# Decay matrices of a state-space layer, computed and split in two instructions of four heads instead of one of eight

**Profile.** The page is one execution under the profiler, slowest core; times in us unless marked ns, Lnnn a source line. Parts: engine busy times, 40 slices in busy tenths (PEclk is TensorE's granted clock), DMA queues, the critical chain, the costliest instruction groups (busy, mean ns, idle before and its releaser), DMA issues.

```text
span 3126.6 us, 52841 instructions
## 1 busy us (share of the span) xinstructions
PE 3002.6 (96%) x17668; PEld 1515.1 (48%) x17668; DVE 2398.0 (77%) x4138; ACT 2031.0 (65%) x3579; POOL 342.7 (11%) x406
## 2 busy tenths in 40 slices
PE   6996999999999999999999799999999999999997
PEld 3553445544545454544545344454545454544553
DVE  5663687887878787878878587887878787878876
ACT  2112576776767676767767576777767676767665
POOL 0000011110111111111111011111111111111111
PEclk8998999999999999999999999999999999999999
DMA  4322321212222221212134321212222221212112
GB/s 158 141 102 77 121 91 54 74 57 77 72 80 73 80 73 53 92 40 91 57 107 153 113 85 55 75 62 77 73 80 73 80 79 52 87 55 80 59 53 85
DMA packets 74831, 253.77 MB, mean 81 GB/s; under 512 B 8577, under 2 KB 13953, under 8 KB 73857
## 3 DMA queue, kind: packets, MB, share of 16 engines
q1 hardware_dynamic: 56064, 182.56, 16.9%
q10 hardware_dynamic: 18432, 67.12, 6.5%
HBM read 219.04 MB, written 30.61 MB: 80 GB/s over the span
## 4 chain that ended last, share of the span: by engine, by line
PE 82%; issue 4%; DVE 2%; ACT 1%; DMA 1%; DVEq 0%; POOL 0%; SPq 0%; ACTq 0%; POOLq 0%
PE m_ps L1217 78%; PE m_ps L1254 2%; PE m_ps L1263 2%; DVE m_conv L1015 1%; DVE m_g L1131 0%; PE m_ps L1281 0%; ACT m_dec L798 0%; ACT m_zT L779 0%; DMA stage_w<-in_w_out 0%; DVE m_y L1125 0%; ACT m_dec L804 0%; DVE m_conv L1011 0%; DMA out<-m_acc 0%; ACT L804 0%; DMA m_dec<-la_scratch 0%
## 5 line engine op out<-in xcount | busy, mean ns | idle before, releaser
L1217 PE MATMUL m_ps<-xn_hl,W_hl 128*128 128x512 f16 x4608 | 1056.9, 382 | 47.3 <-ACT m_raw L710 17.4
L1217 PE MATMUL m_ps<-W_hl,m_zT 128*128 128x512 f16 x3072 | 709.9, 381 | 10.1 <-DVE m_zT L1032 8.7
L1217 PEld LDWEIGHTS m_ps<-xn_hl,W_hl 128*128 128x128 f16 x4608 | 444.6, 98 | 530.8 <-issue 62.5
L1217 PE MATMUL m_ps<-W_hl,xn_hl 128*128 128x512 f16 x3072 | 698.7, 379 | 0.0
L1217 PEld LDWEIGHTS m_ps<-W_hl,m_zT 128*128 128x128 f16 x3072 | 301.1, 98 | 377.2 <-DVE m_zT L1032 10.8
L1015 DVE SCALAR_TENSOR_TENSOR m_conv<-m_raw,m_cwg,m_conv 128x512 f32<-128x512 f32 x576 | 433.0, 752 | 22.1
L1217 PEld LDWEIGHTS m_ps<-W_hl,xn_hl 128*128 128x128 f16 x3072 | 295.0, 98 | 319.7
L798 ACT ACTIVATE m_dec<-m_dec,m_rec 128x128 f32<-128x128 f32 x1024 | 316.3, 387 | 14.1 <-DMA m_dec<-la_scratch 13.5
L1085 DVE SCALAR_TENSOR_TENSOR m_acc<-m_ps,m_norms,m_acc 128x512 f32<-128x512 f32 x256 | 191.6, 749 | 138.2 <-PE m_ps L1217 133.9
L964 POOL TENSOR_TENSOR m_wx<-m_dtx,m_rec 128x512 f32<-128x512 f32 x128 | 133.7, 1044 | 1311.3 <-DVE m_dtx L1038 1287.2
L419 PE MATMUL p_ps<-W_hl,xn_hl 128*128 128x512 f16 (+1 forms) x1152 | 213.8, 344 | 15.8 <-DVE W_hl L307 15.4
(11 more groups left out here) (129 smaller groups left out, 3803.8 us busy)
## 6 DMA issues: line engine op xcount, KB each, us to landing
stage_w<-in_w_proj SPq DMA_DIRECT2D x160, 512.0 KB, 3.4
m_dec<-la_scratch ACTq DMA_DIRECT2D x128, 512.0 KB, 3.7
stage_w<-in_w_out SPq DMA_DIRECT2D x64, 512.0 KB, 4.6
p_xrow<-in_x SPq DMA_DIRECT2D x16, 512.0 KB, 4.4
part_scratch<-p_orow SPq DMA_DIRECT2D x16, 512.0 KB, 2.9
m_acc<-part_scratch SPq DMA_DIRECT2D x4, 2048.0 KB, 9.4
out<-m_acc SPq DMA_DIRECT2D x4, 2048.0 KB, 7.3
stage_w<-in_w_base SPq DMA_DIRECT2D x8, 512.0 KB, 3.9
```

The source lines that it names most:

```text
L1217: last = nc.tensor.matmul(out, lhs(a), rhs(b), start=first and n == 0, stop=stop and n == 2)
```

**Starting point.**

| what | value |
|---|---|
| time, median of 3 (range) | 3118.82 us (3118.54 to 3123.98) |
| profiled execution: its time / span of its trace | 3128.38 / 3126.6 us |
| TensorE (PE) busy | 3002.6 us, 96% |
| VectorE (DVE) busy, instructions | 2398.0 us, 77%, 4138 |
| ScalarE (ACT) busy, instructions | 2031.0 us, 65%, 3579 |
| mean granted TensorE clock | 0.985 of full |
| mean of one whole-tile instruction: high half (ACT), product (DVE), low half (DVE) | 1047, 1218, 1220 ns |

**Reference program.**

```python
x = L0_attn_hidden_states
xn = _layernorm(x, axis=-1)
x = x + _L0_attn_ref(xn, ...) + _L0_ffn_ref(xn, ...)

# _L0_attn_ref: 64 heads of 64 in 8 groups, state size 128, convolution of 4 taps
proj = jnp.einsum('bld,pd->blp', hidden_states, in_proj_w)     # gate, x, B, C, dt
xBC = jax.nn.silu(conv)
dt_p = jax.nn.softplus(dt + dt_bias)
dA = jnp.exp(dt_p * A)
def step(state, inp):
    dA_t, dtx_t, B_t, C_t = inp
    state = state * dA_t[..., None, None] + dtx_t[..., None] * B_t[:, :, None, :]
    y_t = jnp.einsum('bhpn,bhn->bhp', state, C_t)
    return (state, y_t)
y = jnp.moveaxis(ys, 0, 1) + x * D[None, None, :, None]
# RMS norm by group, times silu(gate)
out = jnp.einsum('bli,di->bld', yn, out_proj_w)
# _L0_ffn_ref: a dense product plus 8 LoRA experts weighted by sparsemax
```

**Patch.** Exponential, product, high half and low half each become two instructions, of heads 0 to 3 and 4 to 7 (`QUAD` = 4). Each half has its own count on the semaphores, so each next step waits for its half only, and TensorE waits for `g_split` before head 0 and again before head 4. The order of the work on the engines stays. The diff:

```diff
+QUAD = HG // 2
...
             def g_out(k):
 
-                act.wait_ge(g_done, k + 1)
-                at_least(act, intra_done, k)
-                nc.scalar.activation(g16[:, 0], dec[:], ACT.Copy).then_inc(g_high, 1)
+                for x in range(2):
+                    hs = slice(x * QUAD, (x + 1) * QUAD)
+                    act.wait_ge(g_done, 2 * k + x + 1)
+                    at_least(act, intra_done, k)
+                    nc.scalar.activation(g16[:, 0, hs], dec[:, hs], ACT.Copy).then_inc(g_high, 1)
...
             def decay_rows(k):
 
-                at_least(act, g_split, k)
+                at_least(act, g_split, 2 * k)
...
             def decay_exps(k):
 
-                act.wait_ge(gap_done, HG * (k + 1))
-                nc.scalar.activation(dec[:], dec[:], ACT.Exp, scale=-1.0).then_inc(exp_done, 1)
+                for x in range(2):
+                    hs = slice(x * QUAD, (x + 1) * QUAD)
+                    act.wait_ge(gap_done, HG * (k + 1))
+                    nc.scalar.activation(dec[:, hs], dec[:, hs], ACT.Exp, scale=-1.0).then_inc(exp_done, 1)
...
                 dve.wait_ge(cb_masked, k + 1)
-                dve.wait_ge(exp_done, k + 1)
-                nc.vector.tensor_tensor(dec[:], dec[:], p_cb.unsqueeze(1).to_broadcast([P, HG, P]),
-                                        ALU.mult).then_inc(g_done, 1)
+                for x in range(2):
+                    hs = slice(x * QUAD, (x + 1) * QUAD)
+                    dve.wait_ge(exp_done, 2 * k + x + 1)
+                    nc.vector.tensor_tensor(dec[:, hs], dec[:, hs], p_cb.unsqueeze(1).to_broadcast([P, QUAD, P]),
+                                            ALU.mult).then_inc(g_done, 1)
...
-                        dve.wait_ge(g_high, k + 1)
-                        nc.vector.tensor_tensor(g16[:, 1], dec[:], g16[:, 0], ALU.subtract).then_inc(g_split, 1)
+                        for x in range(2):
+                            hs = slice(x * QUAD, (x + 1) * QUAD)
+                            dve.wait_ge(g_high, 2 * k + x + 1)
+                            nc.vector.tensor_tensor(g16[:, 1, hs], dec[:, hs], g16[:, 0, hs], ALU.subtract).then_inc(g_split, 1)
...
                 at_least(pe, misc_evac, k)
-                at_least(pe, g_done, k)
+                at_least(pe, g_done, 2 * k)
...
-                        pe.wait_ge(g_split, k + 1)
                         for h in range(HG):
+                            if h % QUAD == 0:
+                                pe.wait_ge(g_split, 2 * k + h // QUAD + 1)
                             o = slice(h * HD, (h + 1) * HD)
                             last = three(p_y[:, o], lambda x: g16[:, x, h, :], lambda x: dx16[:, x, o], True, True)
```

**After the run.** Run time went down by 0.81%.

The kernel after took 3094.7 us, median of 4 runs (3094.05 to 3099.25), against 3120.4 us for the kernel before (now of 4 runs too, 3118.54 to 3123.98): a ratio of 0.9919, 95% interval 0.9902 to 0.9937, about 26 us or 0.8% faster. The profiled execution took 3094.21 us, its span 3092.4.

A forecast was written before the change was run, and what follows sets the result against it. TensorE, busy for 96% of the span, was taken as the bound. About 3.4 us from the loop heads and 2 us from first chunk and tail, against 1 to 2 us for added waits, led to 3114.5 us, range 3108 to 3122.

The forecast's parts named there:

- Late for a reason in its own issue: At one loop head, VectorE begins 7.18 us late; the prediction took this start as given in timing the halved steps.
- The rival with the wrong sign: Loop head: late starts, 84.6 us in 13, grow with VectorE's program, 5 us; time 3125 us; chance of slower 0.12.
- At most 0.64% is at stake.: TensorE's waits for the low half of the split, 13 times, 20.0 us together, were taken as the most to gain.
- 0.28 us per head from the halves: Loop heads: TensorE starts on the first half, its matmuls done at 1244.04 instead of 1244.32; times 12 about 3.4 us.
- The first chunk and the last step, 2 us: First chunk and tail, where TensorE waits 1.10 us for a split queued behind the product: better pipelining, 2 us in all.
- What 128 more waits in TensorE's stream cost, 1 to 2 us: TensorE's instruction stream: 128 added waits may cost about 1 to 2 us, against the gain.
- ScalarE and VectorE in slack: Each chunk: four more instructions for ScalarE and VectorE, some 0.3 us, fall in slack.

**Why the prediction was wrong.**

Predicted were 3114.5 us, in a range of 3108 to 3122; measured were 3094.7. The prediction looked for its gain in the halved instructions, and nearly all of the gain came from something else that the change moved.

**The main cause.** The change put 17 more instructions ahead of VectorE's loop and so moved the loop's head among the blocks in which instructions come in. At the old place VectorE was idle for 4.8 to 8.0 us at each turn of the loop (the late starts: 84.6 us in 13 turns, 6.5 on average), at the new one for 2.6 to 2.8, and through the convolution and the low split this reached TensorE as 12 waits of 18.9 us in all. With 17 one-column memsets of an unused tile put ahead of the loop in the kernel before, and not one instruction halved, it took 3100.0 us against 3125.93 on the same chip: a ratio of 0.9914, where the whole change gave 0.9919 and, on another chip, 0.9913. (On that other chip the 17 memsets gave 0.9925.) With 111 memsets put into the kernel after, which with its own 17 make 128, the late starts came back (86.2 us in 13) and the time rose to 3113.16 us. With 128 in the kernel before they stayed (86.6 us, 3124.57 us on that chip).

**What the late start is.** At each of the 13 turns the kernel before moved two packets on the instruction queue q14 between VectorE's last instruction of one turn and its first of the next, the kernel after one; so it is in the traces of the other kernels too, two packets wherever the late starts stand and one where they do not. At the bad place VectorE's first instruction comes 1.9 to 2.2 us after the start of the second packet. Over the run, 17 or 64 memsets took the kernel before from 169 packets to 156 and 155, and 111 took the kernel after from 169 to 183: one packet for about every turn of a loop that runs 14 times and turns back 13. So at the bad place a turn needs one block more before the convolution can start, and pays 3.9 us for it on average (6.5 against 2.6 us idle; 7.18 against 2.62 at one head). That the first few instructions of the loop end one block and the convolution begins in the next fits all of these runs, but it is inferred: the exact border was not looked for, and the queue's packets do not name their engine. The Trainium skill, page "Runtime: NRT & Kernel Launch", section "Instruction fetch mechanics", says that a taken branch whose target is not in the window held at the time "forces a DMA fetch of the target page before execution can continue". The traces agree for the first packet, which starts 0.4 to 0.7 us after the last instruction of a turn in every kernel, and before which VectorE never goes on; why VectorE at the bad place also waits for the second, that sentence does not say. The same section of the Trainium skill speaks of blocks of 256 instructions; here a shift by 128 left the late starts where they were, and the packets on this queue are about 8.2 KB (1.38 MB in 169), so for VectorE the measurement speaks for 128.

**"Late for a reason in its own issue": the step that failed.** The prediction saw the 7.18 us, wrote that VectorE begins late "for a reason in its own issue", and worked out every time at the loop head with this start kept fixed. It had named the one idle time that everything at the head hung on, and did not ask what set it, or whether an edit that adds instructions to that engine moves it. The runs showed that it moves: with 17 memsets alone the 84.6 us of late starts were gone, and the 14 turns of the loop took 2417.8 us instead of 2444.2.

**The rival with the wrong sign.** The way to a slower time was that the late start grows with the length of the program, 256 more VectorE instructions giving 5 us. The program did grow (4138 to 4394) and the late starts vanished. It is not the length that counts, but the place.

**"At most 0.64% is at stake."** The sum of the waits, 20.0 us, was taken as the bound, and the gain was 0.81%. A wait of TensorE could also take its clock down: after the wait of 2.89 us at one head the granted clock was 0.50 for about 6 us, and the same stretch after the change had 1.00. The clock fell so behind three of the twelve heads, for some 14 us together. In the loop TensorE was busy for 2396.25 us in the kernel before and for 2387.84 with the 17 memsets, with the same number of matmuls: 8.4 us that no row of waits holds. Half of the 14 us, an estimated 7 us, is what the lower clock of the three heads would make of it.

**0.28 us per head from the halves.** Right in kind, and about right in size. With the place kept as before by the 111 memsets, the waits at the 12 heads were 12.8 us in all; with whole instructions they were 18.9 us in the kernel before and 20.9 with 128 memsets. That is 0.5 to 0.7 us less per head; but the 24 matmuls then took 1.13 us instead of 0.86, since they wait for the second half, so 0.24 to 0.41 us is left, or 2.9 to 4.9 us in all, where 3.4 was predicted. The kernel gained more there, about 12.8 us between the medians (3125.93 to 3113.16). In the traces the loop is 7.7 us of it (2444.17 to 2436.44), more than the waits give, since TensorE was also busy for 2.8 us less (2396.25 to 2393.42) although those matmuls took longer; the first chunk and the last step hold 1.8 more, and the rest stays open. Where VectorE is on time this term is zero, for TensorE no longer waits: the 14 turns took 2417.1 to 2417.8 us with whole instructions and 2414.4 and 2418.8 with halved ones.

**The first chunk and the last step, 2 us.** About right: the first chunk's wait fell from 1.13 to 0.24 us, while its 24 matmuls grew from 0.86 to 1.03, and the five waits for a split queued behind the product in the last step fell from 8.7 to 7.6 us together. That is 1.8 us. The time from the last step's first stall to the end does not show it clearly: it was 63.5 to 64.8 us in the five traces with whole instructions and 62.1 to 63.9 in the three with halved ones. The 4.1 us between the kernel with 17 memsets and the kernel after on one chip are within the spread of the runs.

**What 128 more waits in TensorE's stream cost, 1 to 2 us.** The prediction named no row for it, and no run shows it: four turns of the loop took 685.4 us after (1916.64 to 2602.06) and 686.4 us in the kernel before with 17 memsets (1920.60 to 2606.98).

**ScalarE and VectorE in slack.** Right: they are busy 18.5 and 16.9 us longer, and in the loop no row of TensorE's waits for either grew by more than 0.3 us.

**What to carry to other kernels.**

An idle time that ends in "issue" on the first instruction of a hardware loop is no constant: test it by shifting that engine's program by a few empty instructions in an idle spot, at places within a block of 128, before judging any edit that adds or removes instructions ahead of the loop. When an edit gains more than all the waits on its path, look for what else it moved, and try that alone. A short stall of TensorE can cost more than its length, if the granted clock falls behind it; so a sum of waits is not an upper bound.

**What the runs showed of the hardware.**

At each turn of the hardware loop one packet of instructions was moved after VectorE's last instruction, and VectorE went on 2.6 us after that instruction at the earliest, though at the head shown ScalarE's result had been there after 1.87. One block more at the turn cost VectorE some 4.5 us at one head (7.18 against 2.62 us idle) and 3.9 us on average of 13, while 1.5 MB of weights (three transfers of 512 KB at that head) were in flight. The late starts were the same after a shift of 128 VectorE instructions, and shifts of 17 and 64 were both good. Whether the weight transfers make the fetch slower was not tried. The granted clock of TensorE was 0.50 for some 6 us behind a wait of 2.89 us, and fell behind two shorter waits (2.03 and 2.09 us) too, but not behind one of 2.10 us.
